# A macaron layer on one core: VectorE's order in linear attention, the entry into it, and where the squares of the attention are taken

## The diff under test

In a slot, VectorE makes `ktok` at the end of the slot whose keys it holds, ahead of `y1`, and `qd` behind `sc`; both stood at the head of the next slot. The reduction of the next head's weights (`biggest_dve`) goes behind `y1`. ScalarE reads the attention a second time from PSUM, with Square, into `at2`; GpSimd only adds it to `sq`.

In the entry, the first head's weights are bounded and scaled at the feed-forward's first pairs, and three of the splits move a pair ahead; the sums, roots and first two norms go ahead of the last pair's addition. The first slot begins on tiles 0 and 1, does both key-value products early (`early_kv`), and the first two mixes move into it, one of them to GpSimd. `l_xn` lies over the second half of `sq`, which is cleared later.

```diff
+        l_xn = sq[:, 2 * GT:].rearrange("p (s n) -> p s n", s=2)
...
+            def early_kv(k, h, g):
+                project_kv(0, h, g, turned(k, KK))
+                pe.wait_ge(sem("xlo"), past("lin", "xlo") + CH * (g + 1))
+                project_kv(1, h, g, turned(k, VV))
...
-                        pe.wait_ge(sem("xlo"), past("lin", "xlo") + CH * (g + 1))
+                        pe.wait_ge(sem("xlo"), past("lin", "xlo") + CH * g + (CH if has1 else 2))
...
-                        pe.wait_ge(sem("at_ready"), m)
+                        pe.wait_ge(sem("at_ready"), 2 * m)
...
-        MIX_AT, MIX_LATE = {1: [2, 3], 2: [6, 7]}, {1: [4, 5]}
+        MIX_AT, MIX_LATE = {0: [0], 1: [2, 3], 2: [6, 7]}, {0: [1], 1: [4, 5]}
...
                     act.activation(at[:, :], ATP[:, :], ACT.Copy).then_inc(sem("at_ready"), 1)
+                    act.activation(at2[:, :], ATP[:, :], ACT.Square).then_inc(sem("at_ready"), 1)
...
         def first_weights_act(act, q):
+            if q == NP - 2:
+                for kind in (QQ, KK, VV):
+                    whi_act(act, kind, 0, None)
             if q == NP - 1:
-                for kind in (QQ, KK, VV, SS, GG, 4):
+                for kind in (SS, GG, 4):
...
         def first_weights_dve(dve, chain, q):
-            if q == 1:
+            if q == 0:
                 biggest_dve(dve, 0)
-            if q == NP - 2:
                 bound_dve(dve, chain, 0, bank[7][:, 0:2])
                 scale_dve(dve, chain, 0)
             if q == NP:
                 stats_sums(dve, chain, "lin", 0, FIRST, 0)
+                stats_root(dve, chain, "lin", 0, FIRST, 0)
+                for t in (0, 1):
+                    norm_dve(dve, "lin", t, t, True, l_xn)
...
-            for n in (0, 1):
-                mix_x(dve, chain, n)
-            for n in (0, 1):
-                mix(n)
+            mix_x(dve, chain, 0)
+            stats_root(dve, chain, "lin", FIRST, NT, 1)
...
-                if has1:
-                    dve.wait_ge(sem("act_kv"), 2 * (m + 1))
-                    if has2:
-                        dve.wait_ge(sem("kv_ps"), m)
-                        dve.wait_ge(sem("at_ps"), m)
-                    dve.tensor_scalar(ktok[:, :].rearrange("p (c n) -> p c n", c=CH), kvt[:, r1, :, 0, :],
-                                      kdec[:, bass.ds(h1, 1)], None, ALU.mult).then_inc(sem("ktok_ready"), 1)
-                    ... (qd, as below)
...
                     dve.wait_ge(sem("score_ps"), m + 1)
+                    if has2:
+                        dve.wait_ge(sem("at_ps"), m)
                     dve.tensor_tensor(sc[:, :].rearrange("p (c n) -> p c n", c=CH), ...)
                        .then_inc(sem("masked"), 1)
+                    dve.wait_ge(sem("act_q"), m + 1)
+                    dve.tensor_tensor(qd[:, :].rearrange("p (c n) -> p c n", c=CH), ...)
+                       .then_inc(sem("qd_ready"), 1)
...
-                if has0 and g == 1:
-                    biggest_dve(dve, h + 1)
...
                     dve.tensor_tensor(c1[:, 1, :], PX, u4[:, :], ALU.add).then_inc(sem("x_read"), 1)
+                    dve.wait_ge(sem("act_kv"), 2 * (k + 1))
+                    if has1:
+                        dve.wait_ge(sem("kv_ps"), k)
+                    dve.tensor_scalar(ktok[:, :].rearrange("p (c n) -> p c n", c=CH), kvt[:, g % 2, :, 0, :],
+                                      kdec[:, bass.ds(h, 1)], None, ALU.mult).then_inc(sem("ktok_ready"), 1)
                 if has1:
                     dve.wait_ge(sem("act_g"), m + 1)
-                    dve.wait_ge(sem("at_ready"), m + 1)
+                    dve.wait_ge(sem("at_ready"), 2 * m + 1)
                     ...
                     dve.scalar_tensor_tensor(y1[:, :], gate[:, :], 1.0, at[:, :], ALU.add, ALU.mult)\
                        .then_inc(sem("y1_ready"), 1)
+                    if has0 and g == 1:
+                        biggest_dve(dve, h + 1)
...
+            mix_x(pool, chain, 1)
...
-                    chain(pool.tensor_tensor(at2[:, :], at[:, :], at[:, :], ALU.mult))
                     part = sq[:, g1 * GT:(g1 + 1) * GT]
                     chain(pool.tensor_tensor(part, part, at2[:, :], ALU.add))
...
-            ffn_pool(pool, "ffn_a", lambda: first_weights_pool(pool, chain))
+            ffn_pool(pool, "ffn_a", lambda: first_weights_pool(pool, chain), lambda: scaled_pool(pool, chain, 0))
...
-            ffn_pe(pe, "ffn_a", lambda q: bound_pe(pe, 0, bank[7][:, 0:2]) if q == NP - 2 else None)
+            ffn_pe(pe, "ffn_a", lambda q: bound_pe(pe, 0, bank[7][:, 0:2]) if q == 0 else None)
```

More of the change, by code:

```diff
@@ L248, in program @@
         y_lo = sb("y_lo", [P, GT], F32R, where=lctx)
-        turning = ExitStack()
-        l_xn = sb("l_xn", [P, 2, D], where=turning)
-        turning.close()
         at = sb("at", [P, GT], where=lctx)
         at2 = sb("at2", [P, GT], where=lctx)
-        sq = sb("sq", [P, T], where=lctx)
         gate = sb("gate", [P, GT], where=lctx)
@@ L259, in program @@
         sc = sb("sc", [P, GT], where=lctx)
+        sq = sb("sq", [P, T], where=lctx)
+        l_xn = sq[:, 2 * GT:].rearrange("p (s n) -> p s n", s=2)
         kT = sb("kT", [P, GT], where=lctx)
@@ L467, in mem_pairs, with tiles @@
             pair(NP + 1, (NP + 1) % 2)
-        def tiles(eng, chain, steps, tile, before_last=None):
+        def tiles(eng, chain, steps, tile, before_last=None, past_first=None):
             for s in (0, 1):
                 tile(s, s, True, False)
+            if past_first:
+                past_first()
             def pair(j):
@@ L557, in ffn_act, with ffn_pool @@
             pairs(act, None, 0, pair, at)
-        def ffn_pool(pool, phase, before_last=None):
+        def ffn_pool(pool, phase, before_last=None, past_first=None):
             def tile(t, s, first, last):
@@ L563, in tile @@
                 pool.tensor_tensor(xb[:, s, :], x[:, t, :], hb[:, :], ALU.add).then_inc(sem("xb"), 1)
-            tiles(pool, None, 0, tile, before_last)
+            tiles(pool, None, 0, tile, before_last, past_first)
         def ffn_dve(dve, chain, phase, at=None, last=None):
@@ L692, in lin_pe @@
                 turn(t)
+            enter(pe, "lin")
             def product(ps, block, hi_of, lo_of, done):
@@ L761, in slot @@
                 if has0:
-                    project_kv(0, h, g, turned(k, KK))
+                    if has1:
+                        project_kv(0, h, g, turned(k, KK))
+                    else:
+                        early_kv(k, h, g)
                     mixed_in(h, g)
@@ L802, in fifth @@
                         product(PX, S1, *mixed(T1, g), "x_ps")
-                    project_kv(1, h, g, output if has2 else turned(k, VV), fifth)
+                    if has1:
+                        project_kv(1, h, g, output if has2 else turned(k, VV), fifth)
+                    else:
+                        fifth()
                     pe.wait_ge(sem("w_lo_g"), h + 1)
@@ L877, in mix_x @@
             eng.wait_ge(sem("xlo"), past("lin", "xlo") + t2 + 1)
+            done = "x_mix" if n else "x_mix0"
             a1, b1 = x[:, t1, 0:2 * P], x[:, t1, 2 * P:4 * P]
@@ L884, in mix_x @@
             chain(eng.tensor_tensor(a1, b2, a1, ALU.add))
-            eng.sem_inc(sem("x_mix"), 1)
+            eng.sem_inc(sem(done), 1)
         def first_weights_act(act, q):
+            if q == NP - 2:
+                for kind in (QQ, KK, VV):
+                    whi_act(act, kind, 0, None)
             if q == NP - 1:
-                for kind in (QQ, KK, VV, SS, GG, 4):
+                for kind in (SS, GG, 4):
                     whi_act(act, kind, 0, None)
         def lin_act(act):
-            stats_act(act, "lin", FIRST, NT, 1)
             def hi(t):
@@ L906, in mix @@
             def mix(n):
-                act.wait_ge(sem("x_mix"), n + 1)
+                if n == 0:
+                    act.wait_ge(sem("x_mix0"), 1)
+                else:
+                    act.wait_ge(sem("x_mix"), n)
                 raw, hi_, _ = mix_views(n)
@@ L912, in lin_act @@
                 hi(t)
-            mix(0)
-            mix(1)
+            stats_act(act, "lin", FIRST, NT, 1)
+            enter(act, "lin")
             def slot(k, h, g, h1, h2, has1, has2, has0):
@@ L925, in slot @@
                     act.activation(p1[:, :], PX, ACT.Copy).then_inc(sem("x_read"), 1)
+                    if not has1:
+                        mix(0)
                 if has1:
@@ L949, in slot @@
                     silu_kv(0, KK)
+                    if has0 and not has1:
+                        mix(1)
                     if g == 3:
@@ L953, in slot @@
                         hi(t)
-                    for n in MIX_LATE.get(k, []) if type(k) is int else []:
-                        mix(n)
+                    if has1:
+                        for n in MIX_LATE.get(k, []) if type(k) is int else []:
+                            mix(n)
                     if g == 3:
```

(41 more changed lines are left out.)

## What the kernel has to compute

```python
qkv = silu(hidden_states @ qkv_w.T)                       # per head: q, k, v of 128 values
# over blocks of tokens, state kv of 128 x 128 per head:
scores = einsum('bhnd,bhmd->bhnm', cq, ck) * diag_decay
intra  = einsum('bhnm,bhmd->bhnd', scores, cv)
inter  = einsum('bhnd,bhde->bhne', cq * q_decay, kv)
kv     = kv * block_decay + einsum('bhnd,bhne->bhde', ck * k_decay, cv)
attn   = intra + inter
xf     = attn * rsqrt(mean(attn * attn, axis=-1) + EPS)   # over all heads
out    = (sigmoid(hidden_states @ gate_w.T) * norm_w * xf) @ out_w.T
```

## The kernel as it stood

| what | value |
|---|---|
| median of 3 runs | 3530.36 us (3525.08 to 3534.09) |
| the profiled execution | 3529.48 us, span 3527.5 us |
| PE busy | 3215.6 us, 91% of the span |
| DVE busy | 2501.6 us, 71% |
| ACT busy | 1556.6 us, 44% |
| POOL busy | 1212.0 us, 34% |
| PE busy in 1000 to 1600 us (linear attention) | 588.77 of 600 us, granted clock 1.00 |
| PE busy in 100 to 200 us (the entry) | 70.28 of 100 us, granted clock 0.83 and 0.84 |

### Its profile

The page is one execution under the profiler, slowest core; times in us unless marked ns, Lnnn a source line. Parts: engine busy times, 40 slices in busy tenths (PEclk is TensorE's granted clock), DMA queues, the critical chain, the costliest instruction groups (busy, mean ns, idle before and its releaser), DMA issues.

```text
span 3527.5 us, 79178 instructions
## 1 busy us (share of the span) xinstructions
PE 3215.6 (91%) x25774; PEld 2410.7 (68%) x25774; DVE 2501.6 (71%) x4375; ACT 1556.6 (44%) x2955; POOL 1212.0 (34%) x1267
## 2 busy tenths in 40 slices
PE   6799999999999999999999999989677988889976
PEld 5578888888888888888888888867564222222224
DVE  5666666666666666666666666675678888889856
ACT  2333333333333333333333333332532888888874
POOL 2453533443443353344344335441442000000004
PEclk9899999999999999999999999989887999999999
DMA  3100000000000000000000000020001111111101
GB/s 113 39 15 20 16 30 19 16 30 16 19 16 30 19 16 30 19 16 30 16 19 16 30 19 16 30 79 6 0 1 23 24 25 23 23 23 23 23 1 48
DMA packets 42670, 86.38 MB, mean 24 GB/s; under 512 B 12480, under 2 KB 17280, under 8 KB 38112
## 3 DMA queue, kind: packets, MB, share of 16 engines
q1 hardware_dynamic: 42016, 83.32, 7.6%
q10 hardware_dynamic: 576, 2.10, 0.2%
HBM read 60.99 MB, written 8.39 MB: 20 GB/s over the span
## 4 chain that ended last, share of the span: by engine, by line
PE 71%; DVE 12%; issue 6%; ACT 5%; SPq 2%; POOL 2%; DMA 1%; DVEq 1%; ACTq 1%; POOLq 0%
PE psum L723 17%; PE psum L698 15%; PE psum L794 10%; PE psum L435 6%; DVE m L1964 4%; PE psum L1879 4%; PE psum L780 3%; PE psum L775 3%; PE psum L1899 3%; PE psum L818 2%; PE psum L820 2%; PE psum L1834 2%; DVE y L1150 1%; ACT pp L1926 1%; SPq L2060 1%
## 5 line engine op out<-in xcount | busy, mean ns | idle before, releaser
L1964 DVE TENSOR_REDUCE m<-psum 128x1 f32<-128x1024 f32 x512 | 595.6, 1216 | 73.7 <-PE psum L1834 68.0
L1926 ACT ACTIVATE pp<-psum 128x512 f32<-128x512 f32 x1024 | 556.3, 597 | 75.8 <-PE psum L1899 53.3
L943 ACT ACTIVATE kvt<-psum,w_down 128x512 f32<-128x512 f32 x256 | 175.8, 687 | 910.2 <-PE psum L723 910.2
L1127 DVE TENSOR_TENSOR x<-psum,x 128x512 f32<-128x512 f32 x512 | 347.2, 691 | 126.2 <-PE psum L794 116.5
L1879 PE MATMUL psum<-pp,vst 128*32 128x256 f32 (+1 forms) x3840 | 326.6, 412 | 15.5 <-ACT xb L1934 14.1
L1201 POOL TENSOR_SCALAR w_raw<-w_raw,w_up 128x512 f32<-128x512 f32 x132 | 225.6, 1725 | 281.2 <-DVE w_up L1005 281.2
L1150 DVE SCALAR_TENSOR_TENSOR y<-gate,at 128x512 f32<-128x512 f32 x128 | 142.7, 1115 | 246.6 <-ACT at L974 244.7
L723 PE MATMUL psum<-w_lo,xa_hi 128*128 128x256 f16 x2048 | 310.0, 274 | 0.0
L723 PE MATMUL psum<-w_hi,xa_hi 128*128 128x256 f16 x2048 | 308.8, 274 | 0.0
L723 PE MATMUL psum<-w_hi,xa_lo 128*128 128x256 f16 x2048 | 307.8, 273 | 0.0
L1247 POOL TENSOR_TENSOR at<-at 128x512 f32<-128x512 f32 x128 | 148.5, 1160 | 408.0 <-ACT at L974 399.8
(11 more groups left out here) (288 smaller groups left out, 7564.3 us busy)
## 6 DMA issues: line engine op xcount, KB each, us to landing
w_raw<-in_w_heads SPq DMA_DIRECT2D x33, 1024.0 KB, 4.8
ow_raw<-in_ow_heads SPq DMA_DIRECT2D x32, 256.0 KB, 2.5
qst<-qkt_hi SPq DMA_DIRECT2D x256, 32.0 KB, 1.9
x<-in_x SPq DMA_DIRECT2D x4, 1024.0 KB, 14.1
dt_tab<-in_decay SPq DMA_DIRECT2D x32, 128.0 KB, 2.0
x_kept<-x SPq DMA_DIRECT2D x4, 1024.0 KB, 4.3
x_in<-x_kept SPq DMA_DIRECT2D x4, 1024.0 KB, 9.0
qst<-qkt_lo SPq DMA_DIRECT2D x128, 32.0 KB, 2.0
```

What stands on the lines that cost most here:

```text
L1127: dve.tensor_tensor(x[:, tt, :], OUTP[c % 2][:, :], x[:, tt, :], ALU.add)\
L1926: act.activation(pp[:, 4 * (st % 2) + i, :], ST[(4 * st + i) % 3][:, :], ACT.Exp, scale=1.0 / float(np.sqrt(HD))).then_inc(sem("probs"), 1)
L1964: dve.tensor_reduce(m1[:, col:col + 1], SB[slot_of(d, i)].rearrange("p h n -> p (h n)"), AX, ALU.max).then_inc(sem("max_read"), 1)
```

## Expected

TensorE was taken to set the pace in the 32 heads, waiting on VectorE's order. Heads 32, entry 16 and exit 1 us sum to 49 us, from 3530 to 3481 us, range 3460 to 3504 us.

## On the chip

Run time went down by 2.2%.

The changed kernel takes 3450.03 us (median of 4 runs, 3447.91 to 3452.02) against 3528.2 us before (median of 4 runs): a ratio of 0.9776, 95% interval 0.976 to 0.9793, a gain of 78 us. The profiled execution has a span of 3450.2 us, 77.3 us less.

A forecast was written before the change was run, and what follows sets the result against it.

The forecast's parts named there:

- the main mechanism: In the heads TensorE sets the pace; its waits for ktok and c come from VectorE's order, which the change rearranges.
- the term for the heads: Linear attention's heads: 37 us from the removed waits for ktok and c, counted as 32 us after something comes back.
- the two that the prediction counted: TensorE's waits in each head, once for ktok and once for c, about 34 us in a stretch of 1950 us.
- 22.5 and 11.9 us in 1950 us: Heads: gains expected from removing the waits for ktok (22.5 us) and c (11.9 us), scaled together to 37 us.
- 1 us was forecast: Exit behind the last head: the change gives perhaps 1 us.
- The 5 us counted as given back: Heads: 37 us cut to 32 us, as the moved reduction ends only some 0.3 us before TensorE wants its bound.
- 16 us were forecast: Entry: 16 us from earlier weight scaling, norms and key-value products, with tile turning and clearing of x still limiting it.
- going ahead of the last addition: Entry: the norms go ahead of the last addition, with weights scaled earlier; some 6 us, estimated.
- The further 10 us expected from early key-value products: Entry: both key-value products run while the tiles are mixed, some 10 us more.
- 152.91 us for the start of the first product on mixed tiles: Entry before the change: first product on mixed tiles placed at 152.91 us, 20.6 us after the first norms at 132.27 us.
- The Square holds nothing up, as forecast: Slots: Square costs ScalarE about 0.57 us, but runs beside y1 and releases its bank early; nothing on the path.
- the feared 0.57 us in each of 128 slots: Rival: Square or qd behind sc holds TensorE every slot, 73 us in all, ending at 3554 us; chance of slower 0.03.

## Review

### Why the prediction fell short

The kernel went from 3528.2 to 3450.03 us, 78 us faster, where 3481 us, 49 us faster, was forecast, with a range down to 3460 us. **The direction and the main mechanism were right; the term for the heads was too small, 32 us where the trace shows 57.9 us.** The waits that VectorE's order had caused went away; they had cost 1.94 us in each head, where the two that the prediction counted are listed with 1.05 us.

- **Main cause: ktok, made ahead of y1 instead of behind y_lo.** With this move alone the kernel took 3484.18 us against 3525.53 us: 41 us. TensorE had waited for ktok twice a head, at the state product of the first slot and, in the third slot, ahead of the small product that bounds the next weights. From start to start of its operations this cost 0.92 and 0.45 us a head, 42 us in 31 heads. With ktok alone moved, a head took 66.58 us instead of 67.97 us.
- **Second: the reduction of the next head's weights, 2.28 us, out of the way of c1.** With it put back, the changed kernel took 3470.54 us, 17 us more than the kernel beside it on the same chip, which differs besides only in where the squares are taken, and a head took 66.58 us instead of 66.00 us. From start to start the wait for c1 was 0.58 us a head, 18 us in all.
- **The step that failed** was to take the idle time that is listed beside a wait, 22.5 and 11.9 us in 1950 us, as what TensorE would get back. A row of matmuls is 0.38 us long while the next group starts 0.22 us after it; when TensorE waits, that overlap of 0.16 us is lost as well, and behind the waits for ktok the first group took 0.10 us longer. A wait listed with 0.41 us cost 0.58 us, and one listed with 0.66 us cost 0.92 us. The Trainium skill says under "Perfetto Trace Analysis", Tensor Engine Instruction, that the end of a matmul in a profile is worked out from its size and not seen; the overlapping rows here agree, and only the starts can be subtracted.
- **One wait stood in the wrong term.** Of the 22.5 us, 4.5 us were a single wait for ktok at the exit, behind the last head; the exit as a whole gave 2.3 us, where 1 us was forecast.
- **A wait was left out**, as it seems because its releaser read "issue". The waits of the kernel before, 400 to 2350 us, have a third row:
```profile
PE psum L680 <- issue: 5.6, 29, 0.2
```
  The product at L680 stands in TensorE's program behind the wait for ktok. With ktok alone moved, the row is gone, so ktok had held it.
- **The 5 us counted as given back did not come.** The reduction was thought to end 0.3 us before TensorE wants its bound. VectorE after, around a change of slots (start us, us):
```profile
252.90 0.49 DVE L1167 TENSOR_SCALAR ktok<-kvt,kdec 128x512 f32<-128x512 f32 x1
254.80 0.69 DVE L1174 SCALAR_TENSOR_TENSOR y<-gate,at 128x512 f32<-128x512 f32 x1 [1.41 <-ACT at L997]
255.41 2.28 DVE L1017 TENSOR_REDUCE w_max<-w_raw 128x2 f32<-128x2048 f32 x1
```
  The reduction ends at 257.69 us and the product for the bound starts at 258.81 us, right behind its neighbour: 1.1 us to spare.
- **The entry was sized right for a wrong reason.** 16 us were forecast up to the first addition into x and 15.0 us came. But the new entry alone moves that mark by only 8.6 us (its time was 12 us less, 8 to 16 us by the interval); the new order inside the slots alone moves it by 6.7 us, by its work in the first two slots. The norms did come 5.4 us earlier (126.88 against 132.27 us), but going ahead of the last addition, which takes 1.3 us, is the smaller part of it. Shortly ahead of them VectorE does six small operations on the tiles' sums; before, these took 5.1 us, while GpSimd was still at work on weights and tiles, and after only 1.2 us, with GpSimd idle. The last of the six, before and after:
```profile
128.64 1.18 DVE L365 TENSOR_SCALAR ve<-sm 128x14 f32<-128x14 f32 x1
```
```profile
125.32 0.17 DVE L363 TENSOR_SCALAR ve<-sm 128x14 f32<-128x14 f32 x1
```
  So most of the 5.4 us, as the traces read, came from GpSimd being done sooner, since the weights are scaled earlier; no run separates the two. The first product came 9.1 us earlier (133.58 against 142.70 us). The further 10 us expected from early key-value products did not: the next slot's first product is 8.8 us earlier (154.91 against 163.69 us), no more than the first one. The prediction also took 152.91 us for the start of the first product on mixed tiles; that was the second, the first began at 150.25 us, and it begins at 149.49 us after the change.
- **The Square holds nothing up, as forecast, and no gain from it shows either.** With the squares back on GpSimd the kernel took 3453.23 us, a ratio of 0.9794 (0.9778 to 0.981) against 0.9776 (0.976 to 0.9793) with the change, and the next stage began no later than in the changed kernel. qd behind sc brought no wait: TensorE is busy 1800 of 1800 us in the middle of the heads. So the feared 0.57 us in each of 128 slots did not appear.

What stays open: the 6.7 us of the first two slots. With ktok alone moved the first addition began at 208.68 us instead of 212.05 us, so 3.4 us of them are ktok's. With the reduction put back in the changed kernel it began at 196.57 us against 197.04 us, no later, so the reduction doesn't show there; what gave the other 3.3 us no run tells, and qd was not moved by itself. Nor was any edit of the entry tried alone. By the times, ktok's 41 us and the reduction's 17 us leave some 7 of the 65 us that the new order in the slots gave by itself; the interval of that time is 6 us to either side and can't split them further.

### What to carry to other kernels

Price a wait of TensorE by the distance of the starts around it, against the same two operations where nothing holds them, not by its listed idle time; here the three waits of a head, listed with 0.41, 0.66 and 0.19 us, cost 0.58, 0.92 and 0.45 us. Count a wait that is listed as "issue" too when a semaphore wait stands ahead of the instruction. Ask of a total whether it recurs: one wait of 4.5 us at the exit was counted here as if it belonged to the heads. On an engine that serves TensorE, make what TensorE wants next before what waits for a third engine: moving one 0.9 us operation ahead of y1 was worth more than half of the gain.

### What the runs showed of the hardware

The second mix of the entry went to GpSimd so that two engines could share the work. VectorE and GpSimd after (start us, us):
```profile
136.99 0.83 DVE L895 TENSOR_TENSOR x<-x 128x256 f32<-128x256 f32 x1
```
```profile
136.76 0.78 POOL L895 TENSOR_TENSOR x<-x 128x256 f32<-128x256 f32 x1
```
VectorE by itself, before:
```profile
143.47 0.42 DVE L881 TENSOR_TENSOR x<-x 128x256 f32<-128x256 f32 x1
```
Beside GpSimd VectorE's operation takes 0.83 us instead of 0.42 us, about as long as GpSimd's own. The two mixes took from 136.01 to 140.42 us on both engines together, 4.4 us; VectorE alone had done both from 143.01 to 147.69 us, 4.7 us. y1 shows the same in the heads: 1.1 us in the mean beside GpSimd's multiplication, 0.69 us where GpSimd no longer multiplies. The Trainium skill, "SBUF — State Buffer", Who interferes with whom, says that a VectorE operation with two SBUF inputs contends with a GpSimd operation that reads SBUF, because its second input comes through a read interface that the two engines share; these rows agree.
